# A 16-batch audio layer stack on one core: the causal mask moved from TensorE products to GpSimd selects, the per-head shift spread through a DRAM scratch, value products of eight heads, a banded filter, the input loaded first, and a new order of stages

## The chip, the cores and the metric

One of the eight cores of a Trainium2 chip. The metric is the device time of one execution in microseconds (us); a verdict compares medians of runs on the same chip. TensorE is PE (its weight loads PEld), VectorE DVE, ScalarE ACT, GpSimd POOL; SyncE (SP) only issues transfers.

## The reference, cut to what matters

```python
# x: (16, 250, 256); every step adds to h, with a layer norm ahead of each of the last four
s = conv1d(pad(x, 32 in front), decay_w)              # 32 taps, the same for all 256 channels; T = 251 rows
h = (s @ Wv.T + bv * sum(decay_w)) @ Wo.T + bo
# first attention ("f"): 16 heads of 16, causal, every fourth column left out
att = softmax(where(tril and s % 4 != 3, q @ k.T / 4, -inf));  h += (att @ v) @ Wp + bp
# feed-forward: 1024 hidden, ReLU, both products' inputs rounded to an 8-bit float, output to 16 bits
h += quantize(fp8(relu(y @ w1.T + b1)) @ fp8(w2).T + b2)
# second attention ("g"): scores are minus distances
att = softmax(-sqrt(max(|q|^2 + |k|^2 - 2 q.k, 1e-12)));       h += (att @ v) @ wo.T + bo
# routed experts: top 1 of 8 with a capacity of 100 rows, one shared expert matrix
h += gate * kept * (y @ w_expert + b_expert)
```

## The kernel before, in words

Sixteen batches of 251 rows pass one after the other through some 90 stages. A stage name begins with `tok` (filter), `f_` (first attention), `ff_` (feed-forward), `g_` (second attention) or is `moe0`, `moe1`, `route`, `count` (experts). Every engine has a list of its stages in a fixed order, the table `PLAN`, with a lag to each: in turn t an engine works through its list once, and stage s with lag n treats batch t - n. So one turn does one batch's work, spread over four batches. Turns 0 to 2 fill the pipe, turns 3 to 15 are a loop, turns 16 to 18 empty it. Each engine takes its list strictly in order and waits on semaphores for what the others make; an engine's turn need not begin when another's does.

The stages that the change and the prediction touch:

- `tok_s` multiplies a batch by the filter as a 250 x 256 Toeplitz matrix `toep` (L780, L783), `tok_h` by `wc`, the product of the two weight matrices, which the kernel makes first (L724 to L727) together with a bias (`bvb`, L985).
- `f_a0` to `f_a5` make the first attention's scores once, for the row maxima (DVE, L1084, L1088); `f_m` turns these round (L856), ACT writes them out (`nm`), and a transfer lays them as a row into `f_Q`. `f_b0` to `f_b7` make the scores again, transposed, for two heads each. There a causal mask is added by two products per head with a constant `mask_k` (L867, L869), then ACT takes the exponential into `fpr` (L671).
- `f_v0` to `f_v3`, `g_v0` to `g_v3`: probabilities times values, four heads each, in four column groups of PE (L764), and ACT takes each result out (L676).
- `ff_a0` to `ff_a3`, `ff_b`: the feed-forward (L924, L934); ACT writes the hidden rows (L709).
- `g_a0` to `g_a7` make the distances for the row minima (DVE, L1105), `g_m` and `g_near` turn the minima into `near16`. `g_b0` to `g_b7` make the distances transposed (L886); ACT takes logarithm (`g_b`, L687) and half exponential (`g_d`, L690), DVE takes off the minimum (`g_d` on DVE, L1117), ACT takes the exponential (`g_e`, L693) into `gpr`. The minimum of a head has to stand in all 128 partitions for that: `g_c0` to `g_c7` spread it with products of `near16` and a constant `head_row` (L875).

Results of PE lie in eight banks of PSUM: three single ones for most stages (`banks[0:3]`), two pairs for all scores (`f_a`, `f_b`, `g_a`, `g_b`, in turns), one single one for the value products. A stage waits until the bank's last content has been read. `fpr` holds 8 heads, `gpr` 12, so that `f_b4` waits for `f_v0`, `g_b6` for `g_v0`.

SP issues all transfers, also in the order of a list: input (`tok_x`), the copies of queries and keys into `f_Q`, `f_K`, `g_Q`, `g_K`, the output. POOL writes constants, clears these four tiles and does two residual additions (`f_r`, `g_r`) and the squares of the keys (`g_p`, L586, L588).

Of the kernel before, what the change touches and what calls it, by code (L numbers as in the profile page):

```python
# [34 lines left out]
TP = 256  # L35
# [34 lines left out]
    "sync": [("f_ql", 1), ("f_kl", 1), ("f_m", 1), ("tok_x", 0), ("g_q", 2), ("g_k", 2), ("g_ql", 2),  # L70
             ("g_kl", 2), ("g_sq", 2), ("out", 3), ("f_q", 0), ("f_k", 0)],
    "gpsimd": [("f_r", 0), ("g_p", 1), ("g_r", 1)],
# [6 lines left out]
               ("f_m", 1), ("g_q", 2), ("g_sqq", 2), ("g_u", 3), ("f_b0", 1), ("g_k", 2), ("f_b1", 1),  # L79
               ("f_b2", 1), ("f_b3", 1), ("g_o", 3), ("f_b4", 1), ("f_b5", 1), ("g_sq", 2), ("f_v0", 1),  # L80
               ("g_t2", 3), ("f_v1", 1), ("f_b6", 1), ("f_b7", 1), ("f_v2", 1), ("route", 3), ("g_b0", 2),
               ("tok_s", 0)],
# [123 lines left out]
def build(nc, x, conv, wts, out):  # L206
    with ExitStack() as ctx:
# [100 lines left out]
        pre_pe, pre_dve = sem("pre_pe"), sem("pre_dve")  # L310
# [919 lines left out]
```

## Time and profile before

| | |
|---|---|
| median of 3 runs | 1131.49 us (1130.02 to 1133.42) |
| profiled execution | 1132.29 us, of which the span of the trace is 1130.5 us |
| busy share of the span | PE 90%, DVE 68%, ACT 64%, POOL 9% |
| mean granted TensorE clock | 0.973 |
| moved by DMA | 40.67 MB |

The span runs from the first to the last instruction in the trace. Busy shares are means over filling, steady turns and emptying, which have different limits; in the page's strip of 40 slices PE stands at nine tenths or more from the seventh slice to the thirty-fifth.

### The profile page before, as it was taken

What the parts mean: (1) busy time and instruction counts of PE and PEld (TensorE: products, weight loads), DVE (VectorE), ACT (ScalarE), POOL (GpSimd) and SP (SyncE); (2) the same over time, 40 slices, a digit from 0 to 9 for tenths busy, and PEclk for the clock granted to TensorE, in tenths of its full rate; (3) what the DMA queues carried; (4) which work ended last, traced back from release to release, by engine and by line L of the source; (5) the groups of instructions that cost most, each with busy time, mean ns of one, the idle gap of its engine ahead of it and who ended that gap; (6) DMA issues with size and microseconds to landing.
All of it is one profiled execution on the core that took longest, in us unless ns stands there. A gap on an engine that the chain in (4) does not pass through costs nothing.

```text
span 1130.5 us, 24608 instructions
## 1 busy us (share of the span) xinstructions
PE 1022.4 (90%) x8540; PEld 782.5 (69%) x8540; DVE 764.1 (68%) x1679; ACT 728.6 (64%) x1265; POOL 98.8 (9%) x98
## 2 busy tenths in 40 slices
PE   1478899999999999999999999999999999998664
PEld 1356677777777777777777777777777777766433
DVE  2234486868687686868687786868686876866562
ACT  0132585766767685867767686867667676867470
POOL 8000101010000101010100101010100001010100
PEclk9799999999999999999999999999999999999976
DMA  2602212121111212121201212121211112120200
GB/s 81 177 11 29 40 30 40 37 37 37 23 26 28 47 28 46 30 38 37 36 25 26 36 28 47 28 38 37 37 38 26 27 25 46 29 40 1 35 5 9
DMA packets 45929, 40.67 MB, mean 36 GB/s; under 512 B 6674, under 2 KB 45644, under 8 KB 45900
## 3 DMA queue, kind: packets, MB, share of 16 engines
q1 hardware_dynamic: 45900, 40.30, 17.7%
q8 instruction: 17, 0.28, 0.1%
q14 instruction: 12, 0.10, 0.0%
HBM read 10.28 MB, written 4.11 MB: 13 GB/s over the span
## 4 chain that ended last, share of the span: by engine, by line
PE 61%; DVE 22%; issue 9%; ACT 3%; DMA 2%; SPq 1%; DVEq 1%; ACTq 0%
PE bank L736 12%; PE bank L924 9%; PE bank L764 9%; DVE g_ext L1105 8%; PE bank L942 3%; PE bank L875 3%; PE pair L866 3%; PE pair L833 3%; PE bank L934 2%; PE bank L745 2%; PE bank L901 2%; PE pair L827 2%; DVE f_stats L1004 1%; PE pair L886 1%; PE pair L828 1%
## 5 line engine op out<-in xcount | busy, mean ns | idle before, releaser
L1117 DVE SCALAR_TENSOR_TENSOR gpr<-gpr,bank 128x1024 f32<-128x1024 f32 x128 | 151.3, 1215 | 55.8 <-PE bank L875 52.2
L1105 DVE TENSOR_REDUCE g_ext<-pair 128x4 f32<-128x1004 f32 x128 | 149.9, 1193 | 12.9 <-PE pair L845 11.2
L687 ACT ACTIVATE gpr<-pair 128x1024 f32<-128x1024 f32 x128 | 129.3, 1025 | 40.9 <-PE pair L886 40.5
L693 ACT ACTIVATE gpr<-gpr 128x1024 f32<-128x1024 f32 x128 | 133.9, 1062 | 6.8 <-DVE gpr L1117 6.7
L690 ACT ACTIVATE gpr<-gpr 128x1024 f32<-128x1024 f32 x128 | 135.7, 1061 | 0.0
L924 PE MATMUL bank<-f_yt,w 128*128 128x256 f32 x512 | 123.4, 385 | 0.8 <-ACT f_yt L613 0.8
L671 ACT ACTIVATE fpr<-pair 128x768 f32<-128x768 f32 x128 | 98.9, 814 | 21.6 <-PE pair L869 19.9
L924 PEld LDWEIGHTS bank<-f_yt,w 128*128 128x128 f32 x512 | 92.4, 190 | 13.7 <-ACT f_yt L613 1.0
L886 PE MATMUL pair<-g_Q,g_K 128*128 128x256 f16 x512 | 77.9, 275 | 9.7 <-DVE g_ext L1105 9.7
L845 PE MATMUL pair<-g_K,g_Q 128*128 128x256 f16 x512 | 77.5, 275 | 6.9 <-DMA g_K<-nl_ 2.4
L764 PE MATMUL bank<-gpr,g_V 128*32 128x256 f32 (+1 forms) x1024 | 71.3, 397 | 6.1 <-ACT g_pv L676 6.1
L866 PE MATMUL pair<-f_Q,f_K 128*128 128x256 f16 x256 | 71.0, 277 | 3.7 <-DMA f_Q<-nm 2.4
L577 POOL TENSOR_TENSOR f_hb<-f_h,row_fo 128x512 f32<-128x512 f32 x16 | 20.4, 1275 | 553.1 <-DVE g_h L1141 542.0
L886 PEld LDWEIGHTS pair<-g_Q,g_K 128*128 128x128 f16 x512 | 46.2, 98 | 31.4 <-DVE g_ext L1105 15.3
L709 ACT ACTIVATE h<-bank,col 128x256 fp8e4<-128x256 f32 x128 | 54.1, 480 | 15.4 <-PE bank L924 15.4
L845 PEld LDWEIGHTS pair<-g_K,g_Q 128*128 128x128 f16 x512 | 48.4, 98 | 22.5 <-ACT gpr L687 7.5
L1088 DVE TENSOR_REDUCE f_ext<-pair 128x4 f32<-128x768 f32 x64 | 59.5, 949 | 3.3 <-PE pair L834 3.2
L676 ACT ACTIVATE f_pv<-bank 128x256 f32<-128x256 f32 x64 | 24.5, 383 | 54.4 <-PE bank L764 54.4
L868 PE MATMUL pair<-f_Q,f_K 128*128 128x128 f16 x256 | 56.7, 221 | 0.0
L867 PE MATMUL pair<-mask_k,identb 128*128 128x128 bf16 x256 | 56.7, 221 | 0.0
L869 PE MATMUL pair<-mask_k,identb 128*128 128x128 bf16 x256 | 56.6, 221 | 0.0
L764 PE MATMUL bank<-fpr,f_V 128*32 128x256 f32 (+1 forms) x1024 | 54.9, 332 | 0.6 <-ACT f_pv L676 0.6
(196 smaller groups left out, 2148.2 us busy)
## 6 DMA issues: line engine op xcount, KB each, us to landing
f_Q<-f_qh SPq DMA_DIRECT2D x32, 128.0 KB, 3.4
f_K<-f_kh SPq DMA_DIRECT2D x32, 128.0 KB, 3.9
...
```

The source lines that it names most:

```text
L671: ac.activation(fpr[:, slot:slot + 2, :], sco.bank(stage)[:, :, 0:384], ACT.Exp, scale=HD ** -0.5).then_inc(sf.pr.sem, 1)
L687: ac.activation(slots, sco.bank(stage)[:].rearrange("p k t -> p (k t)"), ACT.Ln).then_inc(g_log.sem, 1)
L690: ac.activation(slots, slots, ACT.Exp, scale=0.5).then_inc(g_dist.sem, 1)
L693: ac.activation(slots, slots, ACT.Exp, scale=-1.0).then_inc(sg.pr.sem, 1)
L736: mm = pe.matmul(dst[:, n * TP:(n + 1) * TP], lhs[:, m, n * P:(n + 1) * P], rhs[:, m, :], start=(m == 0), stop=(m == 1))
L764: mm = pe.matmul(*args, start=(m == 0), stop=(m == 1), tile_position=(0, 32 * c), skip_group_check=True)
L845: mm = pe.matmul(sco.bank(stage)[:, k, n * TP:(n + 1) * TP], g.Q[:, h, n * P:(n + 1) * P], g.K[:, h, :], start=True, stop=True)
L866: pe.matmul(o[:, 0:TP], f.K[:, h, 0:P], f.Q[:, h, :], start=True, stop=False, skip_group_check=True)
L886: mm = pe.matmul(sco.bank(stage)[:, n, k * TP:(k + 1) * TP], g.K[:, h, n * P:(n + 1) * P], g.Q[:, h, :], start=True, stop=True)
L924: mm = pe.matmul(gen.bank(stage)[:, n * TP:(n + 1) * TP], w1[:, m, (2 * k + n) * P:(2 * k + n + 1) * P], f.yt2[:, m, :], start=(m == 0), s ...
L1105: ve.tensor_reduce(g.ext[:, :, 2 * n2:2 * n2 + 2].rearrange("p k j -> p j k"), sco.bank(stage)[:].rearrange("p h (k t) -> p h k t", k=2)[: ...
L1117: ve.scalar_tensor_tensor(t, t, CLOSEST, shift[:, None, :].to_broadcast([P, 2, 2 * TP]), ALU.max, ALU.subtract).then_inc(g_shift.sem, 1)
```

## The change

- The causal mask of `f_b` is no longer added by PE. Each head now takes two products instead of four, written so that its two diagonal blocks lie side by side, and after ACT's exponential a POOL `affine_select` sets what lies above the diagonal to zero, both heads of a stage at once. A new signal (`f_exp`) tells POOL and PE's banks that the exponential is done; `f_v` waits for the selects.
- `g_c0` to `g_c7` are gone. SP writes `near16` (8 KB) to a scratch in DRAM and reads it back into all partitions as `nearb` with two transfers of 512 KB; DVE's `g_d` reads `nearb` from SBUF instead of a PSUM bank.
- Value products take eight heads to a stage: `f_v0`, `f_v1`, `g_v0`, `g_v1`, two of ACT's evictions in one. `fpr` holds 12 heads.
- `tok_s` multiplies 160 columns of the filter's first block instead of 256.
- SP loads `toep` and the first input ahead of the filter's weights; PE's weight products come after the first `tok_s`. The four large tiles are cleared by DVE instead of POOL, in words of twice the width.
- `PLAN` is a new table: other orders, and lags that begin a turn elsewhere (PE's turn begins at `ff_b`).

```diff
-    "gpsimd": [("f_r", 0), ("g_p", 1), ("g_r", 1)],
+    "gpsimd": [("f_b5", 1), ("f_b6", 1), ("f_b7", 1), ("g_r", 2), ("f_b0", 0), ("f_b1", 0), ("f_r", 0),
+               ("g_p", 1), ("f_b2", 0), ("f_b3", 0), ("f_b4", 0)],
...
-            load(wvt, halves(wts["tok_Wv"]), loaded_filter)
-            load(wot, halves(wts["tok_WoT"]), loaded_filter)
-            load(toep[:, 0, :], conv[0:P, :], loaded_filter)
-            load(toep[0:TIN - P, 1, :], conv[P:TIN, :], loaded_filter)
+            load(toep[:, 0, :], conv[0:P, :], loaded_taps)
+            load(toep[0:TIN - P, 1, :], conv[P:TIN, :], loaded_taps)
...
+                if stage == "g_near":
+                    sp.wait_ge(g_n16.sem, g_n16.at(b))
...
+                    sp.dma_start(near_d, near16[:, :]).then_inc(g_nd.sem, 16)
+                if stage == "g_nb":
+                    sp.wait_ge(g_nd.sem, g_nd.at(b))
...
+                    for n in range(2):
+                        sp.dma_start(nearb[:, n * NH // 2:(n + 1) * NH // 2, :],
+                                     bass.AP(near_d.tensor, n * NH // 2 * TP, [[0, P], [TP, NH // 2], [1, TP]])).then_inc(g_nb[n].sem, 16)
...
+                if stage.startswith("f_b"):
+                    n2 = int(stage[3:])
+                    t = fpr[:, 2 * n2 % NPF:2 * n2 % NPF + 2, 0:2 * P]
+                    po.wait_ge(f_exp.sem, f_exp.at(b, n2 + 1))
+                    settled(po)
+                    po.affine_select(out=t, in_=t, compare_op=ALU.is_ge, fill=0.0, base=0,
+                                     pattern=[[0, 2], [0, 2], [1, P]], channel_multiplier=-1).then_inc(sf.pr.sem, 1)
...
-                        pe.matmul(o[:, 0:TP], f.K[:, h, 0:P], f.Q[:, h, :], start=True, stop=False, skip_group_check=True)
-                        pe.matmul(o[:, 0:P], identb[:, :], mask_k[:, :], start=False, stop=True, skip_group_check=True)
-                        pe.matmul(o[:, TP:TP + P], f.K[:, h, P:TP], f.Q[:, h, P:TP], start=True, stop=False, skip_group_check=True)
-                        mm = pe.matmul(o[:, TP:TP + P], identb[:, :], mask_k[:, :], start=False, stop=True, skip_group_check=True)
+                        pe.matmul(o[:, 0:P], f.K[:, h, P:TP], f.Q[:, h, P:TP], start=True, stop=True)
+                        mm = pe.matmul(o[:, P:P + TP], f.K[:, h, 0:P], f.Q[:, h, :], start=True, stop=True)
...
-                    await_result(ve, f"g_c{n2}", b)
+                    ve.wait_ge(g_nb[n2 // 4].sem, g_nb[n2 // 4].at(b))
...
-                    shift = gen.bank(f"g_c{n2}")
+                    shift = nearb[:, 2 * n2:2 * n2 + 2, :].rearrange("p h t -> p (h t)")
```

The next two pieces show PE in the loop before: one `f_b` stage's first head (scores into a pair of banks, with the mask's products between), then one value stage of four heads.

```order
L866 MATMUL pair1<-f_Q,f_K 128x256 [waits f_probs]
L867 MATMUL pair1<-mask_k,identb 128x128
L868 MATMUL pair1<-f_Q,f_K 128x128
L869 MATMUL pair1<-mask_k,identb 128x128
...
L764 MATMUL bank3<-fpr,f_V 32x256 [waits f_pv_ready]
L764 MATMUL bank3<-fpr,f_V 32x256 x3
L764 MATMUL bank3<-fpr,f_V 32x128 x4
```

And PE now, from the last `f_b` stage (L900, L901) over `g_w` (L766) to the first two `g_a` stages (L879) and the value stage `g_v1` (L794):

```order
L900 MATMUL pair0<-f_Q,f_K 128x128 [waits f_exponentials]
L901 MATMUL pair0<-f_Q,f_K 128x256
...
L766 MATMUL bank0<-wg_v,g_yt 128x256 [waits g_rest,g_yt_ready]
L766 MATMUL bank0<-wg_v,g_yt 128x256 x3
...
L879 MATMUL pair1<-g_K,g_Q 128x256 [waits f_exponentials]
...
L879 MATMUL pair0<-g_K,g_Q 128x256 [waits f_exponentials]
...
L794 MATMUL bank3<-gpr,g_V 32x256 [waits f_pv_ready]
L794 MATMUL bank3<-gpr,g_V 32x256 x15
```

The two products with `mask_k` are gone, a value stage has 16 products in place of 8, and the first two `g_a` stages now stand behind the last two `f_b` stages, whose exponentials (`f_exponentials`) must have emptied their pairs of banks.

The second place is ACT in the loop around the exponentials of `f_b` (L671 before, L698 now). Before, from `f_b5` to the first logarithm of `g_b` (L687):

```order
L671 ACTIVATE fpr<-pair0 128x768 [waits f_b_full]
L647 ACTIVATE nh_<-bank0,nscale 64x256 [waits g_sq_full]
L676 ACTIVATE f_pv<-bank3 128x256 [waits f_v_full,f_n1_full]
...
L613 ACTIVATE g_yt2<-bank1 128x512 [waits g_t2_full,moe_full]
...
L671 ACTIVATE fpr<-pair1 128x768 [waits f_b_full]
...
L713 ACTIVATE r_ex<-r_dif 128x16 [waits routing]
...
L687 ACTIVATE gpr<-pair0 128x1024 [waits g_b_full]
```

Now, from the eviction of the squared lengths (L675) to the last exponentials of the second attention (`g_e`, L720; `g_d` is L717, the eviction of a value stage L704):

```order
L675 ACTIVATE nh_<-bank2,nscale 64x256 [waits g_sq_full]
...
L698 ACTIVATE fpr<-pair1 128x768 [waits f_b_full]
L717 ACTIVATE gpr<-gpr 128x1024 [waits g_log]
...
L698 ACTIVATE fpr<-pair0 128x768 [waits f_b_full]
...
L704 ACTIVATE f_pv<-bank3 128x512 [waits f_v_full]
L720 ACTIVATE gpr<-gpr 128x1024 [waits g_shifted]
```

Behind these rows now follow `f_b6`, `g_e6`, `f_b7`, `g_e7` in turns: passes over the second attention's `gpr` stand between the first attention's exponentials, where before the first attention's stages stood nearly alone.

The third place is POOL's loop: before it held a residual addition (L577), the squares (L586, L588) and a second addition (L581).

```order
L577 TENSOR_TENSOR f_hb<-f_h,row_fo 128x512 [waits g_h_ready]
L584 ISA
L586 TENSOR_TENSOR sq<-g_kh,g_kl 128x512 [waits g_sq_full,g_rest]
L587 ISA
L588 TENSOR_TENSOR sq<-sq 128x512 [waits g_squares_k]
L581 TENSOR_TENSOR g_hb<-g_h,row_go 128x512 [waits result,g_h_ready]
```

Now the selects (L615) stand before and behind them; of three and of two in a row one is shown:

```order
L615 AFFINE_SELECT fpr<-fpr 128x2x256 [waits f_exponentials]
...
L602 TENSOR_TENSOR g_hb<-g_h,row_go 128x512 [waits result]
...
L598 TENSOR_TENSOR f_hb<-f_h,row_fo 128x512 [waits g_h_ready]
L605 ISA
L607 TENSOR_TENSOR sq<-g_kh,g_kl 128x512 [waits g_sq_full,g_rest]
L608 REGISTER_ALU
L609 TENSOR_TENSOR sq<-sq 128x512 [waits g_squares_k]
...
```

The selects of `f_b2` to `f_b4` now wait behind the squares, and `f_v0` on PE waits for the first two of these.

## Rows read from the trace of the kernel before

**Rows 1.** The page, part 1: busy us, share of the span and instructions by engine.

```profile
PE 1022.4 (90%) x8540; PEld 782.5 (69%) x8540; DVE 764.1 (68%) x1679; ACT 728.6 (64%) x1265; POOL 98.8 (9%) x98
```

**Rows 2.** Busy time of each engine in a stretch of the loop.

```profile
490.00:560.00 70.00, 69.11 (x593) 54.17 (x590) 49.53 (x112) 49.91 (x91) 4.75 (x4) 1.00 0.19 37
```

**Rows 3.** PE's timeline: the same product in two turns (start, length, operation).

```profile
559.97 1.95 PE L736 MATMUL bank<-wg_o,g_ot 128*128 128x256 f32 x8
...
622.70 1.95 PE L736 MATMUL bank<-wg_o,g_ot 128*128 128x256 f32 x8
```

**Rows 4.** Feed-forward's second product, all executions (L934, PE).

```profile
L934 PE MATMUL bank<-w,h x256: 269/273/273, 107.1 to 1044.1; 128*128 128x256 fp8e4 x128
```

**Rows 5.** PE's timeline: a weight product, a transposition, one head of `f_b`.

```profile
617.09 1.89 PE L736 MATMUL bank<-g_yt,wg_q 128*128 128x256 f32 x8
618.82 0.60 PE L745 MATMUL bank<-ident,g_o 128*128 128x128 f32 x4
619.26 0.27 PE L866 MATMUL pair<-f_Q,f_K 128*128 128x256 f16 x1
619.37 0.22 PE L867 MATMUL pair<-mask_k,identb 128*128 128x128 bf16 x1
619.42 0.22 PE L868 MATMUL pair<-f_Q,f_K 128*128 128x128 f16 x1
```

**Rows 6.** PE's timeline: one `g_c` stage and what follows it.

```profile
595.23 0.38 PE L875 MATMUL bank<-near,head_row 128*128 128x256 f16 x2
595.45 1.99 PE L924 MATMUL bank<-f_yt,w 128*128 128x256 f32 x8
```

**Rows 7.** PE's timeline: one value stage between other stages.

```profile
571.56 0.86 PE L764 MATMUL bank<-fpr,f_V 128*32 128x256 f32 x16
572.35 0.61 PE L886 MATMUL pair<-g_Q,g_K 128*128 128x256 f16 x4
```

**Rows 8.** Groups of ACT's instructions (busy us, mean ns; idle before, releaser).

```profile
L693 ACT ACTIVATE gpr<-gpr 128x1024 f32<-128x1024 f32 x128 | 133.9, 1062 | 6.8 <-DVE gpr L1117 6.7
L671 ACT ACTIVATE fpr<-pair 128x768 f32<-128x768 f32 x128 | 98.9, 814 | 21.6 <-PE pair L869 19.9 <-PE bank L764 1.7
L613 ACT ACTIVATE f_ot<-bank 128x512 f32<-128x512 f32 x16 | 9.4, 590 | 3.8 <-PE bank L745 3.8
L609 ACT ACTIVATE f_qh<-bank,col 128x256 f16<-128x256 f32 x32 | 13.4, 470 | 6.9 <-PE bank L736 6.9
```

**Rows 9.** Groups of POOL's instructions, columns as in Rows 8.

```profile
L586 POOL TENSOR_TENSOR sq<-g_kh,g_kl 128x512 f32<-128x512 f16 x16 | 18.4, 1152 | 241.9 <-DVE g_kl L1061 241.9
...
L551 POOL TENSOR_SCALAR_AFFINE_SELECT head_row<-head_row 128x2048 f16<-128x2048 f16 x1 | 2.0, 2004 | 0.0
...
L541 POOL TENSOR_SCALAR_AFFINE_SELECT ident<-ident 128x128 f32<-128x128 f32 x1 | 0.3, 292 | 0.2 <-POOL ones L538 0.2
```

**Rows 10.** Timeline of all engines at the start.

```profile
16.49 0.18 DVE L975 TENSOR_REDUCE dws<-dw 128x1 f32<-128x32 f32 x1 [16.49 <-DMA dw<-in_decay]
...
19.45 4.53 DVE L985 TENSOR_SCALAR bvb<-zeros,col,dws 128x128 f32<-128x128 f32 x2
20.31 3.52 POOL L568 MEMSET g_K<- 128x4096 f16 x1
...
24.18 3.50 PE L724 MATMUL bank<-sq 128*128 128x256 f32 x8 [24.18 <-DVEq L987]
...
32.05 1.99 PE L736 MATMUL bank<-wc,st_ 128*128 128x256 f32 x8 [0.75 <-ACT st_ L613]
```

**Rows 11.** DMA issues: KB each, median us from issue to landing.

```profile
gpr<-in_w2T SPq DMA_DIRECT2D x1, 1024.0 KB, 6.0
...
wg_o<-in_g_o SPq DMA_DIRECT2D x1, 256.0 KB, 8.5
...
f_Q<-nm SPq DMA_DIRECT2D x16, 8.0 KB, 1.8
```

**Rows 12.** Groups of DVE's instructions, columns as in Rows 8.

```profile
L1117 DVE SCALAR_TENSOR_TENSOR gpr<-gpr,bank 128x1024 f32<-128x1024 f32 x128 | 151.3, 1215 | 55.8 <-PE bank L875 52.2 <-ACT gpr L690 3.6
```

More of the change, by code:

```diff
@@ L69 @@
 PLAN = {
-    "sync": [("f_ql", 1), ("f_kl", 1), ("f_m", 1), ("tok_x", 0), ("g_q", 2), ("g_k", 2), ("g_ql", 2),
-             ("g_kl", 2), ("g_sq", 2), ("out", 3), ("f_q", 0), ("f_k", 0)],
-    "gpsimd": [("f_r", 0), ("g_p", 1), ("g_r", 1)],
[6 rows of a table removed]
[L79 to L82, printed above, removed]
[11 rows of a table removed]
-    "vector": [("g_a4", 3), ("f_y", 1), ("g_a5", 3), ("g_w", 3), ("f_o", 2), ("g_a6", 3), ("g_a7", 3), ("g_m", 3),
[3 rows of a table removed]
-               ("g_n0", 3), ("g_n1", 3), ("g_q", 2), ("g_k", 2), ("g_o", 3), ("g_z", 3), ("g_sq", 2), ("moe0", 3),
-               ("moe1", 3), ("route", 3), ("g_a0", 2), ("count", 3), ("g_a1", 2), ("f_n0", 1), ("g_a2", 2),
-               ("f_n1", 1), ("tok_h", 0), ("g_a3", 2)],
+    "sync": [("tok_x", 0), ("f_m", 1), ("g_q", 2), ("g_k", 2), ("g_ql", 2), ("g_kl", 2), ("g_sq", 2),
+             ("f_q", 0), ("f_k", 0), ("f_ql", 0), ("f_kl", 0), ("g_near", 2), ("g_nb", 2), ("out", 3)],
[4 rows of a table added]
+               ("g_t", 2), ("f_b1", 1), ("f_b2", 1), ("g_e3", 3), ("g_sqq", 2), ("g_q", 2), ("g_k", 2),
[3 rows of a table added]
+               ("g_d0", 2), ("f_t", 0), ("f_u", 1), ("f_q", 0), ("g_b1", 2), ("g_o", 3), ("g_d1", 2), ("g_m", 2),
+               ("f_k", 0), ("g_t2", 3), ("f_o", 1), ("g_b2", 2), ("g_near", 2), ("f_t2", 1), ("g_b3", 2),
+               ("g_d2", 2), ("g_b4", 2), ("route", 3), ("ff_a0", 1)],
+    "tensor": [("ff_b", 2), ("g_b5", 3), ("f_m", 1), ("tok_s", 0), ("f_w", 1), ("f_b0", 1), ("f_b1", 1),
[10 rows of a table added]
+               ("ff_b", 2), ("g_s", 2), ("g_y", 2), ("g_d3", 3), ("f_w", 1), ("g_d4", 3), ("g_q", 2), ("g_k", 2),
[3 rows of a table added]
+               ("g_z", 3), ("g_m", 2), ("f_o", 1), ("f_k", 0), ("f_z", 1), ("moe0", 3), ("moe1", 3), ("route", 3),
+               ("count", 3), ("f_a0", 0), ("f_a1", 0)],
 }
@@ L295, in build @@
         near = sb("near", [P, 2, NH])
-        near16 = sb("near16", [P, TP], F16)
-        head_row = sb("head_row", [P, NH, P], F16)
+        near16 = sb("near16", [NH, TP], F16)
+        nearb = sb("nearb", [P, NH, TP], F16)
         z = sb("z", [P, 2, D])
@@ L349, in build @@
         g_n16 = signal("g_near16", 1)
+        g_nd = signal("g_near_out", 1, 16)
+        g_nb = [signal(f"g_near_in{n}", 1, 16) for n in range(2)]
         g_log = signal("g_log", NH // 2)
@@ L362, in build @@
             "f_t2": (sf.yt2, 1), "g_t2": (sg.yt2, 1), "ff_b": (f_h2b, 1), "g_sq": (g_nl, 1),
-            "moe0": (m_z, 2), "moe1": (m_z, 4), "count": (m_r, 11), **{f"g_c{n}": (g_shift, n + 1) for n in range(8)},
+            "moe0": (m_z, 2), "moe1": (m_z, 4), "count": (m_r, 11),
             **{f"ff_a{k}": (f_hid, 2 * k + 2) for k in range(4)},
@@ L393, in turns, with last_pair @@
                         yield turn, stage, sequence(name, turn, stage, it), it
+        def last_pair(slot, slots):
+            return max(n for n in range(NH // 2) if 2 * n % slots == slot)
         def first(b):
@@ L533, in settle @@
                 po.wait_ge(made, n)
-            for t in (zeros, ident, identb, mask_q, mask_k, heads_of, lead, epsc, near16, head_row):
+            for t in (zeros, ident, identb, mask_q, heads_of, lead, epsc):
                 step(po.memset(t[:], EPS if t is epsc else 0.0))
@@ L566, in _ @@
             assert n == SMALL, n
-            for t in (f.Q, f.K, g.Q, g.K):
-                step(po.memset(t[:], 0.0))
-            assert n == MADE, n
             po.wait_ge(loaded_first, 16 * N_FIRST)
@@ L658, in _ @@
                 if stage == "g_near":
-                    await_read(ac, "g_c7", b)
+                    ac.wait_ge(g_nd.sem, g_nd.before(b))
                     await_result(ac, stage, b)
-                    ac.activation(near16[0:NH, :], gen.bank(stage)[0:NH, 0:TP], ACT.Copy).then_inc(g_n16.sem, 1)
+                    ac.activation(near16[:, :], gen.bank(stage)[0:NH, 0:TP], ACT.Copy).then_inc(g_n16.sem, 1)
                 if stage.startswith("f_b"):
@@ L681, in _ @@
                         if 2 * n2 >= NPG:
-                            sig, n = result(f"g_v{(2 * n2 - NPG) // 4}")
-                            ac.wait_ge(sig.sem, sig.at(b, n))
+                            await_result(ac, f"g_v{(2 * n2 - NPG) // 8}", b)
                         else:
-                            await_read(ac, f"g_v{max(2 * p for p in range(NH // 2) if 2 * p % NPG == 2 * n2) // 4}", b)
+                            await_read(ac, f"g_v{last_pair(2 * n2, NPG) // 4}", b)
                         await_result(ac, stage, b)
@@ L792, in _ @@
                     bank_free(gen, turn, stage, it)
+                    if stage == "f_t" and first(b):
+                        pe.wait_ge(made, SMALL)
                     flip(stage, layer.y)
@@ L958, in _ @@
         def _(ve):
-            ve.wait_ge(loaded_filter, 16 * N_FILTER)
-            ve.wait_ge(made, SMALL)
+            for t in (f.Q, f.K, g.Q, g.K):
+                ve.memset(t[:], 0.0).then_inc(zeroed, 1)
             own = sem("pre_steps")
@@ L988, in _ @@
             ve.wait_ge(pre_pe, 1)
-            step(ve.tensor_copy(pair(wc), banks[0][:, :]))
-            step(ve.tensor_tensor(hbias[:], banks[1][:, 0:D], row["bo"][:], ALU.add))
+            step(ve.tensor_copy(pair(wc), pairs[0][:, 0, :]))
+            settle()
+            ve.engine_nop().then_inc(pre_dve, 1)
+            ve.wait_ge(pre_pe, 2)
+            step(ve.tensor_tensor(hbias[:], pairs[1][:, 0, 0:D], row["bo"][:], ALU.add))
             settle()
```

114 lines of the change are left out of this document (62 added, 52 removed), and 38 rows, old and new, of the table PLAN.

## The prediction

> **What bounds the kernel now.** I read four views in this order. The page's busy shares first: PE 90%, ACT 64%, DVE 68%, POOL 9% [rows 1]. A mean over filling, steady turns and emptying can mislead, so next a stretch from the middle: there PE works 69.1 of 70 us at the full granted clock (1.00, 2.4 GHz), DVE and ACT some 50 [rows 2]. Then the length of a steady turn, from the same product in two turns: 622.70 - 559.97 = 62.73 us [rows 3]. Last, how many such turns there are: `ff_b` runs from 107.1 to 1044.1, the second being the start of its last product, so the sixteenth `ff_b` starts near 1042.4 and fifteen turns lie between [rows 4]. The span of 1130.5 us is thus 107.1 to the first `ff_b`, 935.3 for fifteen turns (mean 62.4) and 88.1 from the last `ff_b` to the end. Only in the middle does PE's list set the time; the ends are chains of one batch through all engines. The profiled execution is 1132.29 us, 1.8 over its span and 0.8 over the median.
>
> **What leaves PE in a turn.** A weight product (four products of 256 columns) takes 618.82 - 617.09 = 1.73, so 0.43 a product; a 16-bit product of 256 columns 619.37 - 619.26 = 0.11, one with the mask, of 128 columns, half of that, 0.055 [rows 5].
> - Masks: 16 heads, two each: 32 x 0.055 = 1.8.
> - `g_c`: 595.45 - 595.23 = 0.22 a stage [rows 6], eight stages: 1.8.
> - Banded filter: 96 of 256 columns less in two products: 2 x 96/256 x 0.43 = 0.3.
> - Value products: an `f_v` stage takes 572.35 - 571.56 = 0.79 [rows 7]. Four products go side by side, so its columns account for 0.43 + 0.21 = 0.64; 0.15 is the start of a stage, and with the gap ahead of it perhaps 0.25. Four stages fewer: 0 to 1.0; I take 0.6.
>
> Together 4.5 a turn (3.9 to 4.9): with PE's list alone a turn would be 62.7 - 4.5 = 58.2.
>
> **What the new order adds.** Look at ACT from the start of a turn to `g_e7`, which `g_v1` on PE waits for. By the new list that stretch holds 14 passes over 1024 elements (8 `g_e`, 3 `g_d`, 3 `g_b`), 133.9/128 = 1.05 each: 14.6; 8 exponentials of `f_b`, 98.9/128 = 0.77: 6.2; four evictions of 512 elements at 0.59: 2.4; six half passes of `g_sqq`, `g_q`, `g_k` at 13.4/32 = 0.42: 2.5 [rows 8]; and small ones, some 1.4 (an estimate from these). Sum 27.1. Neighbouring passes overlap: all ACT groups add up to 798 us where the engine was busy for 728.6 [rows 1], so 27.1 becomes 24.8. ACT also waits there for DVE's statistics of `g_s` (half a us) and begins about 0.35 ahead of PE: `g_e7` is done 25.0 after PE's `ff_b` starts. PE's list up to `g_v1` (five weight products 8.7, `ff_b` 1.8, six score stages of `g` at 0.44, eight `f_b` at 0.33, two value stages 3.4, the rest 2.9, and 0.6 for gaps) is 22.6. So PE waits some 2.4 a turn, mostly at `g_a0`, `g_a1` and `g_v1`, behind `f_b6`, `f_b7` and `g_e7`; bounds 0 (ACT got ahead in the turn before) and 4. In the second part ACT has about 18 us of work for 33 of PE's, so this wait does not grow. It takes in what PE idles today, 0.9 of 70 us, 0.8 a turn [rows 2]. A steady turn: 58.2 - 0.8 + 2.4 = 59.8.
>
> **What I cost at nothing.**
> - The selects: 128 elements take 0.29, 2048 take 2.00 on POOL [rows 9], so 512 take about 0.63; eight are 5.1 a turn on an engine that is busy 4.75 of 70. They delay `f_v0`, which waits for the selects of `f_b2` and `f_b3` behind `g_p`. `g_p` (1.15 and about as much again [rows 9]) begins when `g_k`'s remainder is done, some 13.5 into the turn; the two selects end near 17.1, `f_v0` comes up on PE at 18.4. Cover 1.3; at twice the price still enough. Without it each us is a us a turn.
> - The spread: `near16` is ready at about 46 of a turn of 59.8. The scratch takes 8 KB, 1.8 as the `nm` row does; then two reads of 512 KB. Bounds: 1024 KB landed in 6.0 in a fairly free queue, 256 KB in 8.5 behind a dozen others [rows 11]. I take 4 to 5, so the first half stands at about 53, and DVE wants it at 53.8, the second half 14 later. Cover 1 to 2.
> - DVE's `g_d` (1.215 [rows 12]) keeps its price; one input now comes from SBUF instead of PSUM.
>
> **The ends.** At the start DVE's `bvb` ran from 19.45 to 23.98, far longer than 128 columns need, and ended when POOL's clearing of `g_K` did (20.31 + 3.52 = 23.83); PE's weight products waited for it until 24.18, `tok_h` until 32.05 [rows 10]. Now POOL clears nothing large. The filter's loads are issued about 1 us later than today, when the last one had landed at 16.49 [rows 10]; so the products start near 17.2, take 3.5, with copy and bias `tok_h` starts at 21.9: 10.2 earlier. The first batch's `f_b` and `f_v` without masks and with half the stages give some 7 more until `ff_b` (0 to 10): the first `ff_b` at 90. Of the fifteen turns thirteen are full: 13 x 59.8 = 777. The first lacks all stages of the oldest batch, the last those of a batch that does not come; today two such turns are short by 935.3 - 13 x 62.73 = 119.8, that is 59.9 each; more of the work lies at these edges in the new lags, so 53 each (50 to 57): 106. From the last `ff_b` on the last batch goes alone: today 88.1, now the scratch lies in its path, about 6 us (1.8 + 4 to 5), half of which ACT's other passes fill: 91 (88 to 95). Span 90 + 777 + 106 + 91 = 1064; with 1.8: **1066 us**, 5.8% less than 1131.5.
>
> **The rivals.**
> - PE's list alone sets the turn: ACT works ahead and the 2.4 vanish. For it: today PE idles 0.8 in spite of equally long lists. Against: the new list puts `g_e5` to `g_e7` between the exponentials. Turn 57.4 to 58.2: 13 x 2 less, **1040**.
> - DVE and POOL hold each other up: `g_d` now reads two tiles of SBUF while POOL reads `fpr`. The one clash in the trace is `bvb` against a memset [rows 10]; POOL's other work today falls beside DVE instructions that keep their lengths. Walked through with these durations, five of eight `g_d` of a turn meet a select or `g_p`; each clash costs at most the other's length, 0.6 to 1.2, and about half reaches PE: 1.5 to 2.5 a turn. Turn 61.3 to 62.3: **1092**. The Trainium skill ("SBUF — State Buffer", section on who interferes with whom) says that a DVE instruction with two SBUF inputs and a GpSimd instruction that reads SBUF exclude each other for their whole length; by that rule this is the rival that comes true. No steady row of this trace has such a pair, so it keeps its own chance.
> - Slower: the spread comes late. `g_d0` stands at the head of DVE's turn, ahead of the reduces of `f_a2` to `f_a5`, for which PE's `f_a4`, `f_a5` and then `f_m` wait; every us beyond the cover is a us a turn. Slower than today needs turns over 59.8 + 66/13 = 64.9, so a first half that lands over 5.1 + 5.6 = 10.7 after its issue. The 8.5 for 256 KB behind other loads speaks for it; against it, at that point of a turn only the six copies of queries and keys are in the queue. **1140**.
> - That the change does nothing is excluded: the products are gone from PE's list, which had no slack.
>
> **How the numbers follow.** My case (turns of 58.7 to 61) 0.58, 1052 to 1082 by the turns alone; PE's list alone 0.19; DVE against POOL 0.15; late spread 0.08, of which 0.05 slower than today, 0.02 level and 0.01 still faster. A measurement tells 0.3% (3.4 us) from no change. Faster 0.93, same 0.02, slower 0.05. The range for 8 in 10 reaches from the first rival's upper part to the second: 1038 to 1100.
>
> **What the profile would show.** Right: the stretch with 0.94 to 0.97 of PE busy; two products a head in `f_b`; a turn (distance between equal products) near 59.8; PE's waits topped by `g_a` on ACT's `f_b` passes and by `g_v` on ACT's `g_e`; the first `tok_h` at 22, first `ff_b` near 90, and `g_d` at 1.2 us without waits for `nearb` but in the last batch. Wrong: `g_d` groups of 1.5 us or more, or POOL's selects far over 0.63 (second rival); `f_v` waiting on POOL; DVE waiting on the transfer `nearb` in steady turns (third); PE at 0.98 or more (first). What would upset it most is an error in the turn: each 1 us is 13.

## The result: no faster, 0.5% slower

The changed kernel takes 1138.95 us (median of 20 runs, 1135.15 to 1144.82), the kernel before on the same chips 1132.94 (20 runs): 1.0052 times as long, 95% interval 1.0035 to 1.0069. I had forecast 1066. The profiled execution has a span of 1139.1 us. First the page of the changed kernel, busy shares and the granted clock in 40 slices (against [rows 1]):

```profile
PE 971.5 (85%) x7772; PEld 733.0 (64%) x7772; DVE 771.2 (68%) x1683; ACT 721.2 (63%) x1201; POOL 197.5 (17%) x217
...
PEclk9789999999999999999999999999999999998865
```

PE does 51 us less than before and the kernel is no shorter: PE now waits. Next the busy times turn by turn, cut at the starts of `ff_b` (columns as in [rows 2]; the five rows are the first turn, two turns of the middle, the last turn, and the stretch from the last `ff_b` to the end):

```profile
98.40:155.20 56.80, 47.32 (x375) 36.65 (x374) 32.63 (x66) 30.83 (x56) 9.61 (x12) 1.00 0.29 53
...
282.00:344.10 62.10, 57.61 (x487) 44.25 (x485) 47.04 (x105) 44.60 (x76) 12.20 (x12) 1.00 0.26 51
344.10:408.10 64.00, 59.29 (x487) 44.82 (x486) 47.33 (x105) 44.79 (x76) 12.18 (x12) 0.97 0.26 50
...
977.80:1035.60 57.80, 48.29 (x388) 34.35 (x387) 39.82 (x87) 41.65 (x68) 13.41 (x12) 0.97 0.19 38
1035.60:1139.10 103.50, 54.96 (x334) 34.49 (x334) 47.86 (x107) 47.11 (x65) 5.23 (x3) 0.71 0.11 24
```

The middle turns come in two kinds: six of 62.1 to 62.8 at the full clock, and seven of 63.8 to 64.9 at 0.95 to 0.97. The forecast by its own terms: first `ff_b` 90, it came at 98.4 (8.4 late); thirteen middle turns 777, they took 822.6 (45.6 more); first and last turn 106, now 114.6 (8.6 more); the end 91, now 103.5 (12.5 more). Together 75.1, which is 1139.1 - 1064.

Where PE stands in the turns is told by its waits (us in all, times, the longest):

```profile
PE pair L879 <- DMA g_K<-nl_: 35.9, 16, 3.7
...
PE pair L879 <- DVE g_ext L1134: 14.2, 19, 0.9
...
PE bank L845 <- POOL sq L609: 5.7, 13, 0.5
PE pair L900 <- ACT fpr L698: 5.7, 16, 0.6
```

A wait that the prediction does not name leads: `g_a0` (L879) stands for the last of the four rows of squared lengths that SP copies into `g_Q` and `g_K` (`nh_`, `nl_`). The timeline of one turn (it begins at 534.3) shows the path, PE, SP, POOL and DVE in order of time:

```profile
548.05 1.22 DVE L1146 SCALAR_TENSOR_TENSOR gpr<-gpr,nearb 128x1024 f32<-128x1024 f32 x1
548.21 2.07 POOL L607 TENSOR_TENSOR sq<-g_kh,g_kl 128x512 f32<-128x512 f16 x1 [2.67 <-DVE g_kl L1090]
548.27 1.20 PE L911 MATMUL pair<-g_Q,g_K 128*128 128x256 f16 x8
...
549.79 1.20 SPq L499 DMA_DIRECT2D g_Q<-g_qh  x2
...
553.89 0.55 SPq L523 DMA_DIRECT2D g_Q<-nh_  x1
...
555.74 0.59 SPq L524 DMA_DIRECT2D g_K<-nl_  x1
...
556.02 1.89 PE L766 MATMUL bank<-wg_v,g_yt 128*128 128x256 f32 x8
...
560.21 1.04 PE L879 MATMUL pair<-g_K,g_Q 128*128 128x256 f16 x8 [2.29 <-DMA g_K<-nl_]
...
562.11 0.61 PE L879 MATMUL pair<-g_K,g_Q 128*128 128x256 f16 x4 [0.86 <-DVE g_ext L1134]
```

The rows at 548.27 are `g_b6` and `g_b7` of the batch before, the last readers of the old queries. Only behind them, at 549.79, may SP copy the new ones: six copies of 128 KB, then the four rows, the last issued at 555.74 and waited for until 560.21. PE has run out of other work at 557.91. In the kernel before, `g_b7` stood far ahead of the next copies:

```profile
597.28 0.60 PE L886 MATMUL pair<-g_Q,g_K 128*128 128x256 f16 x4
...
620.02 1.21 SPq L486 DMA_DIRECT2D g_Q<-g_qh  x2
```

Some 23 us lay between them, and PE waited 2.4 us in all for these rows, not 35.9. Behind the standstill the clock sometimes falls; the turn from 470.4 against the turn from 534.3, the stretch of the two waits and then the value stage `g_v1`:

```profile
494.07:498.88 4.81, 1.84 (x13) 1.06 (x12) 2.42 (x3) 2.82 (x5) 1.49 (x2) 0.94 0.00 0
498.88:502.12 3.24, 3.24 (x33) 1.40 (x33) 2.49 (x7) 0.00 (x0) 0.00 (x0) 0.56 0.00 0
...
557.91:562.65 4.74, 1.58 (x13) 1.01 (x12) 2.17 (x3) 2.82 (x5) 1.50 (x2) 1.00 0.00 0
562.65:564.52 1.87, 1.87 (x33) 0.94 (x32) 1.84 (x4) 0.00 (x0) 0.00 (x0) 1.00 0.00 0
```

With the same standstill the stage takes 3.24 at a granted clock of 0.56 (mostly the lower level, 1.2 GHz) or 1.87 at 1.00 (2.4 GHz). These 1.4 are most of the 1.5 by which the two turns differ (over all middle turns the two kinds lie 1.7 apart).

### The profile page after: what moved, and what is told of

Same layout as the page of the kernel before. It is cut to its first block, busy times and chain, and to the rows that moved or that the text cites. A ratio compares the mean times of both kernels' runs of the same rounds, so it can differ in the third digit from the quotient of the medians.

```text
span 1139.1 us, 23264 instructions
## 1 busy us (share of the span) xinstructions
PE 971.5 (85%) x7772; PEld 733.0 (64%) x7772; DVE 771.2 (68%) x1683; ACT 721.2 (63%) x1201; POOL 197.5 (17%) x217
## 4 chain that ended last, share of the span: by engine, by line
PE 31%; DMA 17%; DVE 17%; issue 16%; ACT 7%; SPq 6%; POOL 5%; DVEq 0%; POOLq 0%; ACTq 0%
PE bank L766 8%; PE bank L794 6%; DMA g_K<-nl_ 6%; DMA nearb<-near_scratch 5%; DMA near_scratch<-near 5%; PE pair L879 5%; DVE f_ext L1117 3%; DVE g_ext L1134 3%; PE bank L775 2%; POOL sq L607 2%; PE bank L926 2%; ACT fpr L698 2%; SPq L523 2%; PE bank L845 2%; SPq L504 2%
## 5 line engine op out<-in xcount | busy, mean ns | idle before, releaser
L1146 DVE SCALAR_TENSOR_TENSOR gpr<-gpr,nearb 128x1024 f32<-128x1024 f32 x128 | 160.8, 1279 | 18.5 <-DMA nearb<-near_scratch 10.5
L615 POOL TENSOR_SCALAR_AFFINE_SELECT fpr<-fpr 128x512 f32<-128x512 f32 x128 | 103.0, 811 | 382.8 <-ACT fpr L698 382.6
L717 ACT ACTIVATE gpr<-gpr 128x1024 f32<-128x1024 f32 x128 | 135.8, 1062 | 0.1
L720 ACT ACTIVATE gpr<-gpr 128x1024 f32<-128x1024 f32 x128 | 132.3, 1062 | 3.1 <-DVE gpr L1146 3.0
L949 PE MATMUL bank<-f_yt,w 128*128 128x256 f32 x512 | 126.2, 392 | 1.5 <-ACT f_yt L641 1.5
L879 PE MATMUL pair<-g_K,g_Q 128*128 128x256 f16 x512 | 80.2, 288 | 50.0 <-DMA g_K<-nl_ 35.9
L698 ACT ACTIVATE fpr<-pair 128x768 f32<-128x768 f32 x128 | 101.5, 812 | 3.1 <-PE pair L901 2.9
L602 POOL TENSOR_TENSOR g_hb<-g_h,row_go 128x512 f32<-128x512 f32 x16 | 22.1, 1379 | 452.1 <-DVE res L1209 452.1
L879 PEld LDWEIGHTS pair<-g_K,g_Q 128*128 128x128 f16 x512 | 47.7, 101 | 72.9 <-ACT fpr L698 34.1
L794 PE MATMUL bank<-gpr,g_V 128*32 128x256 f32 (+1 forms) x1024 | 75.4, 444 | 16.3 <-issue 9.9
L704 ACT ACTIVATE g_pv<-bank 128x512 f32<-128x512 f32 x32 | 19.2, 601 | 81.5 <-PE bank L794 81.3
L794 PEld LDWEIGHTS bank<-gpr,g_V 128*32 128x32 f32 (+1 forms) x1024 | 34.2, 127 | 49.2 <-issue 30.8
L1117 DVE TENSOR_REDUCE f_ext<-pair 128x4 f32<-128x768 f32 x64 | 59.5, 948 | 3.4 <-PE pair L868 3.4
L900 PE MATMUL pair<-f_Q,f_K 128*128 128x128 f16 x256 | 48.0, 222 | 8.1 <-ACT fpr L698 5.7
L867 PE MATMUL pair<-f_K,f_Q 96*128 96x256 f16 x256 | 51.6, 279 | 2.2 <-DVE f_ext L1117 1.2
L901 PE MATMUL pair<-f_Q,f_K 128*128 128x256 f16 x256 | 52.3, 273 | 0.0
```

The costliest lines, as they stand in the source:

```text
L615: po.affine_select(out=t, in_=t, compare_op=ALU.is_ge, fill=0.0, base=0, pattern=[[0, 2], [0, 2], [1, P]], channel_multiplier=-1).then_inc ...
L698: ac.activation(fpr[:, slot:slot + 2, :], sco.bank(stage)[:, :, 0:384], ACT.Exp, scale=HD ** -0.5).then_inc(f_exp.sem, 1)
L717: ac.activation(slots, slots, ACT.Exp, scale=0.5).then_inc(g_dist.sem, 1)
L720: ac.activation(slots, slots, ACT.Exp, scale=-1.0).then_inc(sg.pr.sem, 1)
L794: mm = pe.matmul(*args, start=(m == 0), stop=(m == 1), tile_position=(0, 32 * c), skip_group_check=True)
L879: mm = pe.matmul(sco.bank(stage)[:, k, n * TP:(n + 1) * TP], g.Q[:, h, n * P:(n + 1) * P], g.K[:, h, :], start=True, stop=True)
```

## The experiments

Theory A: the transfers into `g_Q` and `g_K` set the turn, and the clock falls behind the standstill. Theory B: DVE and POOL hold each other up. Theory C: PE's list is longer than I worked out. Ratios are to the kernel before, measured beside each run; the changed kernel's is 1.0052. "Tail" is the stretch from the last `ff_b` to the end in the profiled execution (changed kernel 103.5).

**1. `g_Q` read earlier.** Only `PLAN` moves, PE's line and then ACT's (cut to the stages that move and their neighbours):

```diff
-("g_k", 2), ("f_b3", 1), ("g_v0", 3), ("g_b6", 3), ("g_b7", 3), ("tok_h", 0),
+("g_k", 2), ("f_b3", 1), ("g_b6", 3), ("g_b7", 3), ("g_v0", 3), ("tok_h", 0),
-("g_e4", 3), ("f_b3", 1), ("g_v0", 3),
+("f_b3", 1), ("g_e4", 3), ("g_v0", 3),
```

> Only the order moves: on PE `g_b6` and `g_b7` go ahead of `g_v0`, on ACT the exponential of `f_b3` ahead of `g_e4`. Theory A (transfers): SP may copy the new queries into `g_Q` only when `g_b7` has read the old ones (549.3 in the steady turn from 534.3), six copies of 128 KB and the four norm rows behind them then end at 560.0, and PE stands 2.1 to 2.3 a turn at `g_a0` for them. `g_b7` now ends some 1.4 earlier, so the wait falls to 0.7 to 1.0, and with a shorter standstill the clock drops in fewer turns: 1.3 to 2.2 a turn, 13 turns, 1111 to 1122 us. Theory B (DVE and POOL hold each other up) and theory C (PE's list is longer than I worked out): nothing moves, 1135 to 1142.

1111.9 us, 0.9816 (0.9787 to 0.9844): theory A. Two of its turns, and the wait that is left at `g_a0`:

```profile
340.50:401.50 61.00, 57.71 (x487) 44.20 (x485) 47.04 (x105) 44.60 (x76) 12.37 (x12) 1.00 0.27 52
524.00:585.40 61.40, 57.81 (x487) 44.26 (x486) 47.14 (x105) 44.76 (x77) 12.36 (x12) 1.00 0.25 52
```
```profile
PE pair L879 <- DMA g_K<-nl_: 3.9, 11, 1.3
```

Every middle turn now takes 60.9 to 61.8 at the full clock: both kinds of loss shrink, and PE's work is the same. ACT's `f_b3` moved along with PE's two stages; neither move was run by itself, but the wait that fell from 35.9 to 3.9 is the one for the rows.

**2. Mask products back, selects out** (on the changed kernel).

```diff
+                        pe.matmul(o[:, 0:P], identb[:, :], mask_k[:, :], start=False, stop=True, skip_group_check=True)
...
-                    po.affine_select(out=t, in_=t, compare_op=ALU.is_ge, fill=0.0, base=0,
```

> GpSimd's selects are undone: the mask is again added by products of 128 columns in `f_b` (two a head), ACT's exponential alone makes `fpr` ready; all other parts of the change stay. Theory A: the products (1.8 a turn by my sum) fall into time in which PE stands for `g_a0` anyway; that wait shrinks from 2.2 to about 0.5, the turn stays, 1132 to 1143 us. Theory C: PE's list sets the turn, 1.8 times 15 turns is 27 more, 1160 to 1170. Theory B: the selects cost more than the products: POOL no longer delays `g_d` and `g_p`, 1110 to 1130.

1138.65 us, 1.0055 (1.0031 to 1.0078): the same as with the selects. One turn at the full clock:

```profile
597.70:660.00 62.30, 58.88 (x519) 46.16 (x518) 46.58 (x105) 44.72 (x76) 5.66 (x4) 1.00 0.27 51
```

PE is busy 1.3 more, the turn is as long: the products fall into the wait. Theory C is out, and B for the selects.

**3. Value stages of four heads** (on the changed kernel; `PLAN` with eight stages a batch).

```diff
-                for part, m in ((0, 0), (0, 1), (1, 0), (1, 1)):
+                for part, m in ((0, 0), (0, 1)):
```

> Value products of four heads a stage again, as before the change; the eight stages a batch stand around the places of the four merged ones. My reading of the tail: `g_b6` and `g_b7` must wait for the value stage that frees their slots, and behind the merged `g_v0` ACT stands idle in the last batch, and then the merged `g_v1` of 3.3 us lies bare at the end. Then the stretch from the last `ff_b` to the end falls from 103.5 to about 94 to 97, the steady turns stay at 62.3 to 64, 1128 to 1133 us. Rival: the tail is long by the scratch alone: 101 to 104, 1137 to 1142. If merging saved PE 0.6 a turn that now counts, it is 9 us slower: 1148.

1133.41 us, 1.0001 (0.9984 to 1.0017). The time fell as expected, but not where I had said: the tail is still 102.1, while the first `ff_b` came at 94.4 instead of 98.4. PE is busy 59.0 in a full-clock turn instead of 57.6, so merging does take 1.3 off PE, unseen behind the wait. Only 1.3 of the 4 in the filling are a wait that I can name: PE waits 1.3 there for POOL's selects instead of 2.6. The rest is PE's busy time from the first `tok_h` to the first `ff_b`, 49.0 instead of 53.2, which goes with the clock there, 0.86 instead of 0.80; and this need not come from the stages: run 11, with stages of eight heads, has 0.86 too and its first `ff_b` at 95.7. In this profile the first and last turn give 4.2 back, and the middle gains 3.7, as four turns and not seven fall below the full clock.

**4. Selects over two columns** (most of the second pass's mask is left out).

> The selects run over 2 columns instead of 128, so the second pass's mask is left out and the output is not the reference's; the chain of signals stays whole. Theory B: without work of POOL beside it `g_d` goes back from 1.28 to 1.22 and the turn loses 1.5 to 2.5: 1106 to 1119 us. Theory A: the selects stand in nothing that ends last, but for some 0.2 to 0.4 at `f_b7` and `f_v`: 1130 to 1139.

1137.13 us, 1.0050 (1.0026 to 1.0074). The time is that of the changed kernel. Turns of 62.2 to 62.5 and 63.6 to 64.2, as before, so the selects cost nothing in the turns. The first `ff_b` came at 94.0, but PE's wait for the selects in the filling fell by 0.8 alone, from 2.6 to 1.8; the clock in the filling was 0.86 instead of 0.80 here too.

**5. No spread** (`nearb` a constant. It replaces a shift that the division by the row's sum cancels, which I had not seen when I wrote the expectation).

> The spread is left out: `nearb` is filled once at the start with a constant, no scratch is written or read in the turns, so the output is not the reference's; `near16` is still computed. It is made on the changed kernel. Theory A (the transfers into `g_Q` and `g_K` set the turn): turns stay at 62.3 and 64. The tail: if `g_d0` of the last batch (1090.36, 6.9 after `near16`) waits for the scratch, the stretch from the last `ff_b` falls from 103.5 to about 98 and the time is 1131 to 1135 us; if it waits for DVE's routing of the batch before, which ends at the same place (1090.4), the stretch stays within 1.5 and the time is 1136 to 1140. Rival: the spread also costs in the turns (DVE waits 0.75 a turn for `nearb`): 1122 to 1129.

1135.78 us, 1.0001 (0.9986 to 1.0016): 0.5% less than the changed kernel, as in the first reading, but the tail stays at 103.9. The turns gave it, 0.3 each on average: a full-clock turn is 0.5 shorter (61.9), but only two of thirteen had the full clock. Part of both readings is wrong; run 12 takes the tail up again. The wait at `g_a0` stays, 36.3 in all instead of 35.9, so the spread's own traffic is not what makes the rows late.

**6. `g_d5` out of POOL's way** (on the changed kernel, DVE's line).

```diff
-("g_q", 2), ("g_k", 2), ("g_d5", 3), ("g_sq", 2), ("tok_h", 0),
+("g_d5", 3), ("g_q", 2), ("g_k", 2), ("g_sq", 2), ("tok_h", 0),
```

> Made on the changed kernel, one step of DVE's order moved: `g_d5` ahead of `g_q` and `g_k`, into time in which DVE stood still, so that it no longer runs beside POOL's first product of `g_p` (2.07 there, 1.15 where nothing of DVE is beside it). If DVE and POOL held each other up on the path to `g_a0`, `g_sq` comes up to 0.9 earlier, its wait for POOL (0.44) goes and the wait at `g_a0` shortens by 0.3 to 0.9: 1126 to 1135 us. If that path is held by the six copies alone and not by `g_p`, 1136 to 1141.

1154.12 us, 1.0148 (1.0108 to 1.0188): slower, which neither reading had. POOL's product and PE's wait, then the turn around it:

```profile
555.16 1.16 POOL L607 TENSOR_TENSOR sq<-g_kh,g_kl 128x512 f32<-128x512 f16 x1 [1.53 <-DVE g_kl L1090]
...
566.98 1.89 PE L879 MATMUL pair<-g_K,g_Q 128*128 128x256 f16 x8 [2.63 <-DMA g_K<-nl_]
```
```profile
285.40:350.10 64.70, 60.36 (x487) 45.18 (x486) 47.32 (x105) 44.55 (x76) 12.43 (x12) 0.95 0.26 49
541.20:604.30 63.10, 58.92 (x488) 44.75 (x487) 47.38 (x105) 44.89 (x76) 12.45 (x12) 0.97 0.25 51
```

POOL's product is back at 1.16 and `g_sq` no longer waits for it. But the rows go out behind the six copies anyway, so PE only arrives earlier at the same closed door, stands longer in one piece (2.63 against 2.29), and now all middle turns show 0.95 to 0.97. The path is held by the copies; a wait taken away ahead of them cost 1% against the changed kernel.

**7 and 8. Combinations.** The first run's order with `g_d5` moved and `f` in stages of four heads; then the same with 14 slots in `gpr` and ACT's logarithm of `g_b6` ahead of the eviction of `g_v0`.

> The order of the first experiment (`g_b6` and `g_b7` read `g_Q` before `g_v0`), with `g_d5` moved as in the run before this one, and the value products of `f` in stages of four heads, those of `g` in stages of eight. The filling loses the 4 us that four-head stages gave (first `ff_b` at 94 instead of 98), the turns up to 0.5 each: 1101 to 1109 us. Rival: smaller stages cost PE 0.3 a turn and `g_p` no longer counts: 1110 to 1114.

> The combined kernel with 14 slots for the probabilities of `g` instead of 12, and ACT's logarithm of `g_b6` ahead of the eviction of `g_v0`: it no longer waits for `g_v0` to free its slots. ACT stood 1.66 a turn just there. If PE's remaining waits (about 3 a turn, behind `f_b` and `g_e` passes) come from ACT, `g_e7` comes up to 1 earlier and the last batch saves 1 to 2: 1088 to 1100 us. If they do not, it equals the combined kernel within 3.

1115.95 us, 0.9831 (0.9798 to 0.9865), and 1116.8, 0.9828 (0.9793 to 0.9862): no better than run 1, and run 7 is slower than either of its readings. The first `ff_b` comes earlier (94.6 and 95.5 against 97.9), the middle turns lose 0.3 to 0.4 (61.3 to 62.0). Filling ACT's idle time ahead of `g_v0` did not shorten the turn.

**9. The mask products on run 1's kernel.**

> The mask products in place of the selects, as in the second experiment, but on the kernel of the first one, where PE hardly waits for the transfers. If PE's list sets the turn there, the 1.8 a turn that I subtracted for the masks come back: 13 to 15 turns, 1135 to 1139 us against 1112. If ACT's passes set the stretch up to `g_v1` (PE waits some 3 a turn behind the exponentials of `f_b` in that kernel), the products fall into these waits: 1110 to 1118. In between: a part of 0.5 to 1.3 a turn, 1119 to 1130.

1110.13 us, 0.9797 (0.9764 to 0.9831): the mask products are hidden again. PE works 59.1 to 59.5 of 61.3 a turn.

**10. Run 1 with `f` in stages of four heads alone.**

> The kernel of the first experiment with the value products of `f` in stages of four heads; nothing else moved. If the merged stages cost the filling 4 us (first `ff_b` at 94 instead of 98) and save nothing in the turns: 1106 to 1110 us. If four-head stages cost PE 0.3 a turn (as the run with both changes suggests): 1110 to 1114.

1115.51 us, 0.9846 (0.9814 to 0.9879): a little over the second reading; the turns lose (61.4 to 61.9). The first `ff_b` comes at 95.5, but as run 11 has 95.7 in stages of eight heads, the gain in the filling is not shown to come from the stages.

**11. A shorter chain** (run 1, run 6's move, and `f_b3` between `g_q` and `g_k` on PE and ACT).

```diff
-("g_q", 2), ("g_k", 2), ("f_b3", 1), ("g_b6", 3), ("g_b7", 3),
+("g_q", 2), ("f_b3", 1), ("g_k", 2), ("g_b6", 3), ("g_b7", 3),
```

> The kernel of the first experiment, with `g_d5` ahead of `g_q` on DVE, and with `f_b3` on PE and ACT between `g_q` and `g_k`, so that `g_b7` need not wait 1.0 for its exponential, and `g_v0` and ACT's passes behind it come up to 1 earlier. If ACT's list up to `g_e7` sets the turn (my step for the steady turn: 59.8), the turn falls from 61.2 to about 60.2: 1096 to 1103 us. If the transfers hold `g_a0` again as soon as PE comes earlier: 1109 to 1114, or above 1115 with the clock falling in some turns.

1096.42 us, 0.9684 (0.9651 to 0.9718), the fastest. One turn:

```profile
334.90:395.00 60.10, 57.80 (x488) 44.21 (x487) 47.23 (x105) 44.64 (x76) 12.57 (x12) 1.00 0.28 53
```

The middle turns take 59.9 to 60.8, near the 59.8 of my step, and all at the full clock. PE now waits behind `f_b`'s exponentials:

```profile
PE pair L900 <- ACT fpr L698: 9.8, 16, 0.9
PE pair L879 <- ACT fpr L698: 9.1, 14, 1.0
```

It includes run 6's move, which cost 1% by itself. On run 1's order that move made no difference clear of the noise (run 7 against run 10, which differ in nothing else: 0.9831 and 0.9846), so the gain should be that of `f_b3`'s place; this alone was not run.

**12 and 13. The emptying.** DVE does `g_d0` to `g_d2` of the last batch ahead of the routing of the batch before; once without the spread, once with it (one execution each).

> The changed kernel without the spread (`nearb` is a constant), and in the emptying alone DVE does `g_d0` to `g_d2` of the last batch ahead of the routing of the batch before. If the two together hold back the last batch's `g_d0` (neither alone, as the run without the spread showed), the stretch from the last `ff_b` to the end falls from 103.9 to 98 to 101. If ACT's list behind it is what counts, it stays at 103 to 104.

> As the run before this one, but with the spread in place, on the changed kernel: only the order of the emptying on DVE differs. If the spread reaches DVE at about the same time as the routing ends, the stretch from the last `ff_b` stays at 102 to 105 (or grows, since the routing now waits for the spread); if the routing alone held `g_d0` back, it falls to 98 to 101.

Without the spread 1129.3 us and a tail of 101.7; with it 1146.72 and 108.0. DVE of the changed kernel, and of the run with the spread, which then waits for it:

```profile
1089.56 0.88 DVE L1209 SCALAR_TENSOR_TENSOR res<-z,s_g,g_hb 128x256 f32<-128x256 f32 x2
1090.36 3.44 DVE L1146 SCALAR_TENSOR_TENSOR gpr<-gpr,nearb 128x1024 f32<-128x1024 f32 x2
```
```profile
1091.90 1.22 DVE L1151 SCALAR_TENSOR_TENSOR gpr<-gpr,nearb 128x1024 f32<-128x1024 f32 x1 [8.39 <-DMA nearb<-near_scratch]
```

`near16` is begun at 1083.2 in the first and 1085.6 in the second: `g_d0` comes 7.2 and 6.3 later. Routing and spread end at nearly the same place, so taking one away (run 5) frees nothing, and putting the spread first delays both. Both away give 2 of the 12, just short of the first reading.

**14. The mask products on run 11's kernel.**

> The fastest kernel so far (the order with the shorter chain, 1096 us, turns of 60.1 with PE busy 57.7), with the mask products in place of the selects. By PE's busy time the products are 1.6 a turn (59.3 against 57.7 in the two kernels of the earlier order). If ACT's chain still sets the turn, they are hidden once more: 1093 to 1099 us. If the turn is now near PE's list (59.3 and 0.8 of idling that nothing hides), 0 to 1 a turn: 1097 to 1110.

1097.29 us, 0.9693 (0.9676 to 0.9710). One turn:

```profile
395.40:455.70 60.30, 59.26 (x519) 46.11 (x518) 46.67 (x105) 44.81 (x76) 4.75 (x4) 1.00 0.28 53
```

Even with PE at 59.26 of 60.30 the products and the selects give the same time.

## Why the prediction was wrong

**What left PE: right.** Forecast 4.5 a turn, leaving 57.4 of work (59.8 less 2.4 idle); a full-clock turn shows 57.6. That the total fits so well is in part luck, as the terms differ inside: the masks 1.3 to 1.6 (runs 2, 9 and 14) instead of 1.8, merging 1.3 (run 3) instead of 0.6, and so `g_c` and the filter some 1.5 by difference instead of 2.1.

**The step that failed: "So PE waits some 2.4 a turn, mostly at `g_a0`, `g_a1` and `g_v1`, behind `f_b6`, `f_b7` and `g_e7`".** PE idles 4.5 to 5.1 in a full-clock turn, and about half of it, 2.2, for a transfer. I costed ACT's chain into that stretch and left out the other chain into the same `g_a0`: `g_b7` frees `g_Q`, six copies, POOL's squares, `g_sq`, four rows. I counted what the new order takes from PE's list and not that it brings `g_b6` and `g_b7` from far ahead of `g_q` to just behind `g_k`. ACT's chain itself was sized well: `g_e7` ended 26.0 after `ff_b` (at 560.34; 1.0 late), and where the transfers are out of the way the turn is 60.1 (run 11) against my 59.8. In that turn PE idles 2.3, which is nearly my 2.4, but only 1.3 of it stands behind `f_b`'s exponentials; the rest are small waits, 0.3 of them still for the rows. Runs 1, 6 and 11 show that the transfers hold the path. What delays the rows is their place right behind the copies; the last row from issue to landing, in the kernel before, in run 1 and in the changed kernel:

```profile
g_K<-nl_ SPq DMA_DIRECT2D x16, 8.0 KB, 1.8
...
g_K<-nl_ SPq DMA_DIRECT2D x16, 8.0 KB, 2.2
...
g_K<-nl_ SPq DMA_DIRECT2D x16, 8.0 KB, 4.3
```

The first row went out 4.3, 2.2 and 0.3 us after SP was done with the copies. At 1.8 the last row, issued at 555.74, would have landed before PE came up at 557.91 (an estimate from these rows).

**The clock: not costed.** I read 1.00 in the middle of the trace and took it for granted. Seven turns of thirteen lose about 1.7 each, 12 of the 45.6; the other 33 are the longer wait, 62.4 instead of 59.8. In runs 1 and 11, where PE does not stand there, every middle turn has the full clock; in run 6, where it stands longer in one piece, none has.

**The rivals.** PE's list alone did not come. DVE against POOL: the clash is real. The first product of `g_p` over all its executions in the changed kernel:

```profile
L607 POOL TENSOR_TENSOR sq<-g_kh,g_kl x16: 1149/2065/2070, 112.1 to 1051.6; 128x512 f32<-128x512 f16 x16
```

It takes 1.15 at least and 2.07 mostly, 0.92 more, where 1.06 of the `g_d` beside it was left as it began (548.21); and two `g_d` beside selects took 2.79 instead of 2.4 (at 555.50). By the Trainium skill ("SBUF — State Buffer", section on who interferes with whom) such a pair excludes each other for a whole instruction; these rows come near it. But the step from there to the time, "about half reaches PE", was wrong: runs 2 and 4 take the clashes with the selects away, run 6 the one with `g_p`, and no turn gets shorter. That this rival's turn of 61.3 to 62.3 lies near the measured 62.4 is chance. The late spread did not come either, but for 0.3 a turn (run 5): the 8 KB into the scratch took 4.0 us in the median where I had put 1.8, which used up the cover, and DVE waits 0.75 a turn for `nearb`. The slower end that I wanted as a rival existed, as a transfer, on a path that I had not walked.

**"Cost at nothing": the selects.** Half right: 0.81 on average instead of 0.63, hidden in the turns (run 4), with 2.6 us of PE's waits in the filling. But their counterpart, the masks, put at 1.8 a turn, was worth nothing in any of the three orders (runs 2, 9, 14): what sets the turn lies in chains through SP and ACT that PE's work merely fills.

**The ends.** `tok_h` came at 21.94, forecast 21.9, by some luck: the weight products began at 18.0 instead of 17.2, and they and the copy behind them took that much less. "Some 7 more until `ff_b`" failed: from `tok_h` to `ff_b` it is 76.5 where it was 75.1 before. The same stretch in the kernel before, in the changed kernel and in run 12 (columns as in [rows 2]):

```profile
32.05:107.10 75.05, 51.23 (x357) 39.81 (x358) 23.18 (x57) 18.95 (x40) 1.26 (x1) 0.86 0.32 72
...
21.94:98.40 76.46, 53.23 (x358) 42.55 (x358) 26.46 (x61) 18.42 (x38) 6.22 (x9) 0.80 0.38 83
...
22.49:95.80 73.31, 49.72 (x358) 39.54 (x358) 26.37 (x61) 18.41 (x38) 6.22 (x9) 0.84 0.37 86
```

The 32 products of the masks are gone from it, but the new order puts two `f_a` stages of the next batch, 32 products as well, ahead of the first `ff_b`, which I had not counted. PE is busy 2.0 longer, as its clock is lower (0.80 instead of 0.86), and it waits 2.6 for selects. Run 12 has the filling of run 5, stage for stage, and yet 73.3 where run 5 has 75.8: so some 2.5 of the 4 by which runs 3 and 4 are shorter here can be the clock alone, and how the rest divides stays open. The tail was put at 3 for the spread, "half filled", and came out 15 longer than before. The spread and the order of DVE's routing explain 2 of it (run 12), merging 1.4 (run 3); ACT has 19 passes over `gpr` left behind `near16` instead of 15, and the granted clock there is 0.71 instead of 0.78, though PE is busy only 1.3 longer. What makes up the remainder stays open. The ends alone would not have upset the forecast's range: run 11, with its turns near 59.8, takes 1096, and some 25 of the 30 over 1066 lie at its ends.
